# A graph layer with a mixture-of-experts FFN: the transposes of a step in one group, the down products a step later, the second stream of slots movable, and its down weights at another address and requested earlier

### What does this kernel compute?

```python
probs = jax.nn.softmax(x @ router_w, axis=-1)            # 8 experts
gates, idx = jax.lax.top_k(probs, 2)
gates = gates / jnp.sum(gates, axis=-1, keepdims=True)
dense_g = jnp.sum(jax.nn.one_hot(idx, n_exp, dtype=x.dtype) * gates[..., None], axis=-2)
g = jax.nn.silu(jnp.einsum('bsd,edh->bseh', x, w_gate))  # w_gate, w_up: (8, 768, 768)
u = jnp.einsum('bsd,edh->bseh', x, w_up)
expert_out = jnp.einsum('bseh,ehd->bsed', g * u, w_down) # w_down: (8, 768, 768)
routed = jnp.einsum('bse,bsed->bsd', dense_g, expert_out)
shared = jax.nn.silu(x @ ws_gate) * (x @ ws_up) @ ws_down  # hidden width 384
alpha = jax.nn.sigmoid(x @ sg_w + sg_b)
return alpha * shared + (1.0 - alpha) * routed
```

### Which lines change?

In a step j the PE now does the first half of the gate products, then in one group the six transposes of the h of step j-1 and the six of the x of step j+1, then the second half of the gate products, the down products of step j-1, and the up products of step j. The transposes of h go to the PSUM banks of the up products. The adds of a step follow its down products, one step later, and DVE's order is changed to match. The loop that requests new blocks on the SyncE queue is as before; the down products that release a down block now stand one step later in PE's order.

Half 1 may begin o chunks below the last one, o from 0 to 3: DVE computes for each o the steps at which the halves come to new experts, gives a penalty for equal steps and for steps past the end, and takes the o with the least. This is done ahead of the slot numbers; a part of the old sorting is done after them. The first down block of half 1 lies at another address and is requested together with its up block, the waits for the blocks of half 0 ahead of those of half 1 are dropped, and a few stores of rows stand elsewhere in the queue.

```diff
-        EW = [(SMALL + WBO + i * EWW, SMALL + w) for i, w in enumerate((0, EWW, V12 + NT * D + KD * N))]
-        assert NT * D <= 2 * EWW and 2 * EWW >= NT * D + KD * HS - KD * HS // 3 and EWW <= KD * HG + KS * D
+        EW = [(SMALL + WBO + i * EWW, SMALL + w) for i, w in enumerate((0, EWW, V12 + NT * D + KD * N + KD * HG - EWW))]
+        assert NT * D <= 2 * EWW <= NT * D + KD * HS and 6 * D <= KD * N + KD * HG - EWW
...
-        accb = take(2 * D).rearrange("p (b n) -> p b n", b=2)
+        accb = words(SMALL + V12 + NT * D + KD * N + KD * HG, 2 * D).rearrange("p (b n) -> p b n", b=2)
...
-                if b:
-                    sp.wait_ge(s_ew[i], 16)
                 w = (w_gate, w_up, w_down)[i]
                 sp.dma_start(ew[b][i], w[(NE - 1) * b].rearrange("(k p) n -> p k n", p=P)).then_inc(s_ew[i], 16)
             load_expert(0, 0)
             load_expert(0, 1)
-            sp.wait_ge(s_rows, 16 * 2 * NT)
-            load_expert(1, 0)
             def store_rows(t):
                 sp.wait_ge(s_sout, 2 * (t + 1))
                 rows_dma(sp, out_rows[:, t].rearrange("p (c n) -> p c n", n=FW), x2[0:T, t], s_fout)
-            for t in range(NT - 3):
+            for t in range(2):
+                store_rows(t)
+            sp.wait_ge(s_rows, 16 * 2 * NT)
+            load_expert(1, 0)
+            for t in range(2, NT - 4):
                 store_rows(t)
             sp.wait_ge(s_sup, NT)
             load_expert(1, 1)
+            load_expert(1, 2)
             sp.wait_ge(s_sh, NT)
             load_expert(0, 2)
-            store_rows(NT - 3)
-            store_rows(NT - 2)
+            for t in range(NT - 4, NT - 1):
+                store_rows(t)
             sp.wait_ge(s_info, 16 * 2 * NT)
             sp.wait_ge(s_padout, 16)
             sp.dma_start(slot_info[0:HP], info_dram.rearrange("(j h p) c -> p j h c", h=2, p=HP)).then_inc(s_infoin, 16)
-            sp.wait_ge(s_sdn, 2 * NT)
-            load_expert(1, 2)
             store_rows(NT - 1)
...
-            tp.matmul(ps[6][0:1, 8:8 + NE], ech_b[0:NE, 0:1], tri[0:NE, 0:NE], start=True, stop=True).then_inc(s_starts, 1)
+            tp.matmul(ps[6][0:T, 8:9 + NE], ech_b[0:NE, 0:1].to_broadcast([NE, T]), tri[0:NE, 0:NE + 1],
+                      start=True, stop=True).then_inc(s_starts, 1)
...
             def x_transposes(j, b):
                 wait_use(pe, s_xg[b], j, b, 16)
                 for i in range(2):
-                    if not first_two(j):
-                        pe.wait_ge(s_hTs, 2 * j - 3 + i)
                     for k in range(3):
                         ins = tp.transpose(ps[6 + i][:, k * P:(k + 1) * P], xgb[:, b, (3 * i + k) * P:(3 * i + k + 1) * P], ident)
                         if isinstance(j, int) and j == 0 and 3 * i + k < 4 and k < 2 and (i, k) != (1, 1):
                             ins.then_inc((s_g, s_up, s_y)[2 * i + k], 1)
                     ins.then_inc(s_slot_xT, 1)
+            def h_transposes(j, b):
+                for i in range(2):
+                    pe.wait_ge(s_h, 2 * j + 1 + i)
+                    for k in range(3):
+                        ins = tp.transpose(ps[2 + i][:, k * P:(k + 1) * P], hh[:, b, (3 * i + k) * P:(3 * i + k + 1) * P], ident)
+                    ins.then_inc(s_ht, 1)
+            def product(bank, frm, b, k, i, n):
+                for h in range(2):
+                    ins = tp.matmul(ps[bank][HP * h:HP * h + HP, 0:384], frm[:, b, k, HP * h:HP * h + HP],
+                                    ew[h][i][:, k, n * 384:(n + 1) * 384], start=(k == 0), stop=(k == KD - 1))
+                return ins
+            def loads_of(j):
+                return pe.value_load(loads_i[0:1, bass.ds(j, 1)], min_val=32, max_val=16 * (NB1 + 2))
+            def down(j, b):
+                pe.wait_ge(s_ew[2], loads_of(j))
+                if not (isinstance(j, int) and j == 0):
+                    pe.wait_ge(s_yd, 4 * j)
+                for k in range(KD):
+                    if k % 3 == 0:
+                        pe.wait_ge(s_hTs, 2 * j + 1 + k // 3)
+                    for o in range(2):
+                        ins = product(4 + o, hT, b, k, 2, o)
+                ins.then_inc(s_y, 1)
             def tile(j, b):
-                last = isinstance(j, int) and j == NTM - 1
-                loads = pe.value_load(loads_i[0:1, bass.ds(j, 1)], min_val=32, max_val=16 * (NB1 + 2))
-                def product(bank, frm, k, i, n):
-                    for h in range(2):
-                        ins = tp.matmul(ps[bank][HP * h:HP * h + HP, 0:384], frm[:, b, k, HP * h:HP * h + HP],
-                                        ew[h][i][:, k, n * 384:(n + 1) * 384], start=(k == 0), stop=(k == KD - 1))
-                    return ins
+                first = isinstance(j, int) and j == 0
+                loads = loads_of(j)
                 pe.wait_ge(s_xTs, 2 * j + 2)
                 pe.wait_ge(s_ew[0], loads)
                 for i in range(2):
-                    if not (isinstance(j, int) and j == 0):
+                    if not first:
                         pe.wait_ge(s_silu, 2 * j - 1 + i)
                     for k in range(KD):
-                        ins = product(i, xgT, k, 0, i)
+                        ins = product(i, xgT, b, k, 0, i)
                     ins.then_inc(s_g, 1)
-                if not last:
-                    x_transposes(j + 1, 1 - b)
-                def up(i, ks):
-                    for k in ks:
-                        ins = product(2 + i, xgT, k, 1, i)
-                    if k == KD - 1:
-                        ins.then_inc(s_up, 1)
-                def h_transposes(i):
-                    if last:
-                        pe.wait_ge(s_hTs, 2 * j)
-                    else:
-                        pe.wait_ge(s_xTs, 2 * j + 3 + i)
-                    pe.wait_ge(s_h, 2 * j + 1 + i)
-                    for k in range(3):
-                        ins = tp.transpose(ps[6 + i][:, k * P:(k + 1) * P], hh[:, b, (3 * i + k) * P:(3 * i + k + 1) * P], ident)
-                    ins.then_inc(s_ht, 1)
-                def down(blocks):
-                    for k in blocks:
-                        for o in range(2):
-                            ins = product(4 + o, hT, k, 2, o)
-                    return ins
+                    if i == 0:
+                        if not first:
+                            h_transposes(j - 1, 1 - b)
+                        if not (isinstance(j, int) and j == NTM - 1):
+                            x_transposes(j + 1, 1 - b)
+                if not first:
+                    down(j - 1, 1 - b)
                 pe.wait_ge(s_ew[1], loads)
-                if not (isinstance(j, int) and j == 0):
-                    pe.wait_ge(s_h, 2 * j)
-                up(0, range(KD))
-                up(1, range(KD - 2))
-                h_transposes(0)
-                up(1, range(KD - 2, KD))
-                pe.wait_ge(s_ew[2], loads)
-                if not (isinstance(j, int) and j == 0):
-                    pe.wait_ge(s_yd, 4 * j)
-                pe.wait_ge(s_hTs, 2 * j + 1)
-                down(range(2))
-                h_transposes(1)
-                down(range(2, 3))
-                pe.wait_ge(s_hTs, 2 * j + 2)
-                ins = down(range(3, KD))
-                ins.then_inc(s_y, 1)
+                for i in range(2):
+                    for k in range(KD):
+                        ins = product(2 + i, xgT, b, k, 1, i)
+                    ins.then_inc(s_up, 1)
             x_transposes(0, 0)
             over_tiles(pe, tile)
+            h_transposes(NTM - 1, (NTM - 1) % 2)
+            down(NTM - 1, (NTM - 1) % 2)
...
                     act.wait_ge(s_g, 2 * j + 2 + i)
                     sc.activation(gs[:, b, i * 384:(i + 1) * 384], ps[i][:, 0:384], ACT.Silu).then_inc(s_silu, 1)
-                if not last:
-                    take_x(j + 1, 1 - b)
+                    if i == 0 and not last:
+                        take_x(j + 1, 1 - b)
...
+            starts = chs[0:T, 0:NB1]
+            def per_o(x):
+                return x.unsqueeze(1).to_broadcast([T, NO, NB1])
+            step(dv.tensor_scalar(isr[0:T], starts, float(NTM), None, ALU.is_ge))
+            step(dv.tensor_scalar(cha[0:T], starts, -2.0, float(2 * NTM), ALU.mult, ALU.add))
+            step(dv.tensor_scalar(chb_[0:T, 0:1], chs[0:T, NB1:NE], -1.0, float(2 * NTM), ALU.mult, ALU.add))
+            step.wait()
+            step(dv.tensor_tensor(offm[0:T], per_o(cha[0:T]), iota[0:T, 0:NO].unsqueeze(2).to_broadcast([T, NO, NB1]), ALU.subtract))
+            step(dv.tensor_scalar(chw[0:T], iota[0:T, 0:NO], chb_[0:T, 0:1], 1.0e4, ALU.is_gt, ALU.mult))
+            step.wait()
+            step(dv.tensor_tensor(offm[0:T], offm[0:T], per_o(isr[0:T]), ALU.mult))
+            step.wait()
+            step(dv.tensor_tensor(offt[0:T], offm[0:T], per_o(starts), ALU.add))
+            step.wait()
```

(110 more changed lines are left out.)

### Where does the old version spend its time?

How to read it: one execution, slowest core, us unless ns; L and a number is a source line. 1 busy time by engine, 2 the same in 40 slices (tenths; PEclk the granted TensorE clock), 3 DMA queues, 4 the chain that set the end, 5 groups by cost and what they waited for, 6 DMA issues and landing times.

```text
span 1771.8 us, 22359 instructions
## 1 busy us (share of the span) xinstructions
PE 1596.9 (90%) x8656; PEld 1058.4 (60%) x8657; DVE 883.1 (50%) x1592; ACT 306.2 (17%) x452; POOL 158.5 (9%) x159
## 2 busy tenths in 40 slices
PE   1999998999898889898878999989999699999994
PEld 1656666556778889788878555534444244444442
DVE  8238987798875689974786632111111111111111
ACT  0211111101223253451244110100000000000000
POOL 3010000000000000000000007211111011111111
PEclk9999999999999999899999999999999899999997
DMA  7810000000003522062210408925514611162415
GB/s 198 321 41 1 1 24 31 1 1 2 1 1 85 140 62 56 8 186 47 60 43 21 168 5 173 277 81 195 203 40 151 236 48 45 40 209 94 139 32 183
DMA packets 78874, 161.56 MB, mean 91 GB/s; under 512 B 15934, under 2 KB 41584, under 8 KB 78537
## 3 DMA queue, kind: packets, MB, share of 16 engines
q1 hardware_dynamic: 65837, 128.30, 22.8%
q0 software_dynamic: 9568, 23.14, 5.3%
q10 hardware_dynamic: 3388, 9.06, 1.5%
HBM read 126.69 MB, written 36.46 MB: 92 GB/s over the span
## 4 chain that ended last, share of the span: by engine, by line
PE 70%; DVE 15%; DMA 7%; issue 4%; SPq 1%; ACT 1%; DVEq 1%; POOLq 0%; ACTq 0%
PE bank L747 30%; PE bank L1515 5%; PE bank L1422 4%; PE bank L1553 3%; PE bank L1340 3%; PE bank L1330 3%; PE bank L1477 3%; DVE arena L2158 2%; DVE arena L2135 2%; PE bank L659 2%; DVE arena L2111 2%; PE bank L669 2%; DMA arena<-in_L_ffn_w_down_dram 2%; PE bank L1358 2%; DMA arena<-in_x_dram 2%
## 5 line engine op out<-in xcount | busy, mean ns | idle before, releaser
L747 PE MATMUL bank<-arena 128*64 128x384 f32 x3312 | 554.9, 491 | 22.2 <-DMA arena<-in_L_ffn_w_gate_dram 15.9
L747 PEld LDWEIGHTS bank<-arena 128*64 128x64 f32 x3312 | 242.4, 138 | 300.2 <-issue 293.0
L1553 PE MATMUL bank<-arena 125*125 125x198 f32 (+1 forms) x1200 | 199.2, 327 | 33.4 <-DVE arena L2135 33.4
L1553 PEld LDWEIGHTS bank<-arena 125*125 125x125 f32 x1200 | 192.0, 199 | 39.5 <-DVE arena L2135 39.4
L1063 DVE SCALAR_TENSOR_TENSOR arena<-bank,arena 64x384 f32<-64x384 f32 x92 | 52.6, 611 | 312.5 <-DMA arena<-out_dram,arena 202.9
L1515 PE MATMUL bank<-arena 128*125 128x192 f32 x960 | 167.2, 333 | 5.7 <-DVE arena L2189 4.2
L1515 PEld LDWEIGHTS bank<-arena 128*125 128x125 f32 x960 | 160.7, 192 | 6.6 <-DVE arena L2189 4.5
L1970 DVE TENSOR_TENSOR arena<-arena,bank 125x417 f32 x186 | 109.5, 589 | 27.7 <-PE bank L1358 19.7
L849 ACT ACTIVATE arena<-bank 128x384 f32<-128x384 f32 x46 | 22.6, 492 | 552.4 <-PE bank L747 552.4
L2158 DVE SCALAR_TENSOR_TENSOR arena<-arena 125x1250 f32<-125x1250 f32 x60 | 91.2, 1519 | 31.3 <-ACT arena L1733 28.5
L1745 ACT ACTIVATE arena<-arena 125x1250 f32<-125x1250 f32 x60 | 74.8, 1246 | 135.1 <-DVE arena L2158 135.1
(11 more groups left out here) (279 smaller groups left out, 1562.1 us busy)
## 6 DMA issues: line engine op xcount, KB each, us to landing
arena<-in_L_ffn_w_gate_dram SPq DMA_DIRECT2D x9, 2304.0 KB, 10.0
arena<-in_L_ffn_w_up_dram SPq DMA_DIRECT2D x9, 2304.0 KB, 9.3
arena<-in_L_ffn_w_down_dram SPq DMA_DIRECT2D x9, 2304.0 KB, 9.0
arena<-score_rows SPq DMA_DIRECT2D x18, 585.9 KB
expert_in<-arena SPq DMA_DIRECT2D x23, 384.0 KB, 12.3
arena<-expert_in ACTq DMA_DIRECT2D x23, 384.0 KB, 3.2
arena<-in_L_mix_w_qkv_dram SPq DMA_DIRECT2D x3, 2304.0 KB, 24.4
xn_columns<-arena SPq DMA_DIRECT2D x1, 3750.0 KB, 14.0
```

The source lines that it names most:

```text
L747: ins = tp.matmul(ps[bank][HP * h:HP * h + HP, 0:384], frm[:, b, k, HP * h:HP * h + HP], ew[h][i][:, k, n * 384:(n + 1) * 384], start=(k = ...
L1553: ins = tp.matmul(ps[bank][0:T, c * width:(c + 1) * width], ptile[0:T, j % NPT, dt * T:(dt + 1) * T], values(n - first, st), start=(st == ...
```

### What were the times without the change?

| | us |
|---|---|
| time, median of 3 runs (1775.2 to 1776.39) | 1775.86 |
| the profiled execution's own time | 1773.8 |
| its span | 1771.8 |
| TensorE busy in the span | 1596.9 (90%) |
| VectorE busy in the span | 883.1 (50%) |
| time from issue to landing of a gate, up, down block of 2304 KB (median) | 10.0, 9.3, 9.0 |
| requests for gate blocks during the steps, at | 1203.11, 1254.00, 1355.81, 1375.87, 1552.97, 1629.33, 1731.14 |
| two routing operations on DVE that wait for one another (L1016, L1018) start at | 1060.43, 1060.67 |
| the gate products of steps 8 and 9 end and the x transposes begin at about | 1355.81, 1399.96 |
| last two adds on DVE (L1063) start at | 1747.72, 1759.45 |

### Faster or slower?

The edit saved 1.0% of the run time.

The changed kernel takes 1758.14 us (median of 4 runs, 1750.66 to 1759.69) against 1775.53 before (4 runs): ratio 0.9896, 95% interval [0.9865, 0.9927], so about 1% faster. The profiled execution took 1759.64 us with a span of 1757.3. In the traces of after and of the experiments the lines have moved: the experts' products are L760, the transposes of h L754 and of x L744, DVE's h L1095, its copies of the transposed h L1102, its adds L1110.

The account below looks back on a forecast made before the run. The prediction took TensorE to be the bound in the experts' steps, its products and transposes broken only by two waits for weights. It summed 1775.9 - 13 - 7 - 5.7 + 4.5 = 1754 us, range 1745 to 1765.

Parts of the forecast that it names:

- transposes in one group, over all steps: In the experts' steps, one group of twelve costs about 1.7 us instead of 2.3: 0.57 a step, about 13 in all.
- change of expert in both halves at step 9: Gate-block wait of 15.9 us: changes move to steps 8 and 9, a wait of about 10 stays, 7 us saved.
- first down block: TensorE's wait of 5.7 us for the first down block goes.
- more routing arithmetic on DVE: About 15 more dependent DVE operations of 0.24 us while TensorE waits cost 3.5 us.
- last step up to the last product: The undivided last step costs about 1 us.
- way to end slower: Other pairs of expert changes become neighbours; three such waits of 15 us make about 1785 us; slower given 0.04.
- chance of 0.94 for faster: The prediction's chance that the changed kernel ends faster, beside same 0.02 and slower 0.04.

### Why was the prediction right?

The kernel became about 1% faster chiefly because each of the experts' steps takes 24.83 us instead of 25.45, some 13.6 us over 22 steps, and because the longest wait for weights cost 10.4 us instead of 19.0. The forecast was 1754 us in a range of 1745 to 1765; measured were 1758.14. From the first request for an expert's weights to the end, the terms compare as follows (forecast from the prediction, measured from the two traces):

| us | forecast | measured |
|---|---|---|
| transposes in one group, over all steps | -13 | -13.6 |
| change of expert in both halves at step 9 | -7 | -8.6 |
| first down block | -5.7 | -4.3 |
| more routing arithmetic on DVE | +3.5 | +1.7 |
| last step up to the last product | +1 | +6.7 |
| from the last product to the end | 0 | -2.8 |
| sum | -21.2 | -20.9 |

The two traces as wholes differ by 20.6 us from that request on; 0.3 is not assigned. The forecast put the loss at step 9 before at 18.7, counted from 1355.81, where a block is requested; the x transposes begin at 1355.52, so it was 19.0. Its terms give 1754.7, not 1754.

**Transposes.** The forecast took 0.3 us for entering and leaving a group and 0.115 for each transpose, 0.57 saved a step; it is 0.62. With the twelve transposes split into two groups and all else as changed, the step took 25.13 us (the kernel 1760.87), so a group costs 0.30 by itself. That is shown, and not merely argued from the sum.

**Neighbouring changes.** The forecast expected the two changes at step 9 to move to steps 8 and 9 (half 1, the second stream of chunks, begins one chunk lower), and a wait of about 10 us to remain, because a down block that is released a step late holds up the next gate block in the queue. The wait was 8.86 us. The gate products of step 8 end at about 1347.2 (24 products from 1343.30 on), but the gate block is requested only at 1357.71, right behind the down block at 1355.33, and its products should have begun at 1362.9. When half 1 was moved one chunk further, so that no two changes were neighbours, this wait was gone and the kernel took 1737.44 us, a ratio of 0.9808 to before against 0.9896. That the order in the queue, and not merely the two transfers being near in time, makes the block late rests on these request times: requested at 1347.2 and landing in the median 9.6 us, it would by estimate have been there at 1356.8, ahead of 1362.9. An order with the gate block first was not tried. The forecast's way to end slower, three such pairs of neighbours, did not come about: the changes fell to steps 3, 5, 8, 9, 15, 19 and 22, with one pair. (Its price for that, about 1785, is also too low: three waits of 15 us in place of the 10 already counted give 1789.) The Trainium skill, "DMA: Bandwidth & Descriptors", section "Queues, rings and completion order", states that each DMA engine consumes the descriptors of one row in ring order. The trace fits this but does not prove it: the gate block, requested 2.4 us behind the down block, was there 14.0 us after its request, where the median is 9.6, and two blocks sharing the engines would also be slower.

**First down block.** The wait did go, but for 5.7 us forecast only 4.3 were gained (7.7 lost in the first steps with the slow clock, 3.4 after). The request for the rows of slot numbers now came at 1159.98 instead of 1141.90 (12.0 us later, counted from the first request for an expert's block), so DVE formed the first h late and TensorE waited 3.19 us. With the down block requested late again (1752.7 us, ratio 0.989), no wait for it came back: the later down products did it, not the earlier request.

**Routing.** TensorE's wait for DVE's first shared-expert product grew from 2.9 to 5.7 us. Of these 2.8 us, 1.1 came back in the 12 products behind the wait, before and after:

```profile
1058.07 7.02 PE L669 MATMUL bank<-arena 128*125 128x384 f32 x12 [2.90 <-DVE arena L940]
...
1066.95 5.96 PE L679 MATMUL bank<-arena 128*125 128x384 f32 x12 [5.70 <-DVE arena L943]
```

They begin at a granted clock of 0.50 in both, half speed, which lasted less long after; in the four variants of the changed kernel that were run they took 5.76 to 6.26 us. From the group after them, at 1064.93 and 1072.75, to the first products of the experts both traces take 71.4 us, so nothing else came back. Why the slow stretch was shorter behind the longer wait is not shown. The forecast's 3.5 was 0.7 too much for the operations and knew nothing of the clock.

**The last step** is the term that was mis-sized. The forecast gave 1 us for products that nothing overlaps. Measured were 5.3 of waiting and 1.4 of slow clock. The last down products need PSUM banks that the adds of the step before still read, and these wait for a gather that a block of weights, requested at 1712.72, delays. In earlier steps gate products stand in between and hide this. With DVE's copies put ahead of those adds the wait stayed at 4.3; with the last change a step earlier it was 1.3, and no slow clock followed. So some 5.2 of the 6.7 us came from the change of weights that half 1's new place puts into step 22, and what the forecast had in mind cost about 1.5. In return the tail behind the last product was 2.8 shorter: before, unneeded blocks for a change at step 23 were still being loaded in it, and GpSimd's last gather waited 5.4 us for the scatter before it, after 2.7.

So the sum came out within 1 us, but with errors that cancel, the largest of them 5.7 us: that it came so close is luck, while the main terms, the transposes and the change at step 9, were right in mechanism and near in size. The 4 us between 1754 and 1758 are no more than what the unchanged part varies by: the first request for an expert's block came between 1000.0 and 1006.1 us in the six profiled executions, of before, after and four variants of the changed kernel. Only one of these is of before, and it is the earliest, so how much of the 4 us is chance stays open. The chance of 0.94 for faster is borne out for the sign, since the interval of the ratio ends at 0.9927; the gain itself is about 1%, close to the 1.2% that 1754 us stands for.

### What carries over to other kernels?

Where TensorE is the bound, count the times it changes between transposes and products, not the transposes alone: here each group cost 0.30 us beside its transposes. When a product is moved a step later, its buffers also come free a step later; look at what is requested behind them in the same queue, and keep changes of weights out of neighbouring steps and out of the last one (moving half 1 by one more chunk was worth 10.4 us at steps 8 and 9 and 5.2 at the end, together more than the 13.6 of the regrouping). A pipeline that hides a wait in every step shows it in the last, where nothing follows.

### What did the runs show of the hardware?

Between a scatter to DRAM and the gather that waits for it GpSimd stood idle 2.9 us in a quiet step, and 5.2 to 6.7 us where 2304 KB of weights had been requested up to 3.3 us before the scatter (all 13 such cases in the trace of after). After the wait of 8.86 us the next 24 products took 5.42 us instead of 4.09; in three variants of the changed kernel, after waits of 8.8 to 9.0 us, they took 6.40, 7.03 and 6.40, so the price of the slow clock differs between executions by more than 1 us for the same wait. The windows of after (length, busy time and instructions of each engine, then granted clock, DMA share, GB/s) show the lower granted clock in the stretch with the wait alone, and the last line the first 2.27 us behind the wait:

```profile
1300.00:1340.00 40.00, 40.00 (x252) 18.30 (x250) 7.14 (x13) 1.86 (x4) 5.66 (x6) 1.00 0.35 111
1340.00:1380.00 40.00, 31.14 (x190) 14.50 (x188) 6.14 (x12) 3.22 (x7) 5.66 (x6) 0.91 0.72 268
1380.00:1420.00 40.00, 40.00 (x254) 18.27 (x252) 6.12 (x11) 2.35 (x5) 4.70 (x5) 1.00 0.29 94
1371.73:1374.00 2.27, 2.27 (x8) 1.02 (x10) 0.20 (x1) 0.00 (x0) 0.93 (x1) 0.50 1.03 397
```

There it is 0.50, half speed (1.2 GHz); 0.91 is a mean of this and full speed (2.4 GHz). The Trainium skill, "TensorE: Matmul & The Clock Gate", section "What's actually happening", states that the gate has these two levels and falls to the lower one when the engine is idle; that it fell behind this wait, and not in the stretches at 1.00 around it, agrees.
